# Latent attention: who copies the key projection out of PSUM

## The edit

In every step VectorE keeps the copy of the even k unit, and ScalarE takes the odd one, between its two high parts of the previous pair's context. The semaphore `k2_ok` becomes two, `k_even_ok` and `k_odd_ok`. In the part before the loop each of the two engines copies two of the first group's four units.

```diff
-        def k_units(p, b):
-            return 4 * (p // 2 + 1) + 2 * (p % 2) + b + 1
+        def k_units(p):
+            return 2 * (p // 2 + 1) + p % 2 + 1
...
 # TensorE, proj_v
-                                pe.wait_ge(k2_ok.handle, k2_ok.at(0, k_units(p - 1, b)))
+                                pe.wait_ge((k_even_ok, k_odd_ok)[b].handle, (k_even_ok, k_odd_ok)[b].at(k_units(p - 1)))
...
 # ScalarE
-                    def out_high(p):
-                        for r, bank in enumerate((ps_o, ps_p)):
+                    def k_copy(g, u):
+                        act.wait_ge(k2_pe.handle, k2_pe.at(0, 4 * g + (u + 1)))
+                        if s_pe.due(2 * g - 2):
+                            act.wait_ge(s_pe.handle, s_pe.at(2 * g - 2))
+                        nc.scalar.activation(kt[:, g % 2, 2 * u:2 * u + 2].rearrange("p j n -> p (j n)"), banks[1], ACT.Copy) \
+                            .then_inc(k_odd_ok.handle, 1)
+
+                    def out_high(p, halves):
+                        for r in halves:
+                            bank = (ps_o, ps_p)[r]
...
                     x_high(1)
+                    k_copy(0, 1)
+                    k_copy(0, 3)
                     c_high(1)
...
                         if has(p - 1):
-                            out_high(p - 1)
+                            out_high(p - 1, (0,))
+                        if more:
+                            k_copy(g + 1, 2 * i + 1)
+                        if has(p - 1):
+                            out_high(p - 1, (1,))
...
 # VectorE
-                    for u in range(4):
-                        k_copy(0, u)
+                    k_copy(0, 0)
+                    k_copy(0, 2)
...
                             softmax_sum(dve, sm, probs, p, p % 2)
-                        if more:
-                            k_copy(g + 1, 2 * i + 1)
                         if has(p - 1):
                             out_low(p - 1)
```

More of the change, by code:

```diff
@@ L221, in build @@
         sel_ok = count("sel_ok")
-        q2_pe, q2_ok, k2_pe, k2_ok, v2_pe = (
-            count(name, 2) for name in ("q2_pe", "q2_ok", "k2_pe", "k2_ok", "v2_pe"))
+        q2_pe, q2_ok, k2_pe, v2_pe = (count(name, 2) for name in ("q2_pe", "q2_ok", "k2_pe", "v2_pe"))
+        k_even_ok, k_odd_ok = count("k_even_ok"), count("k_odd_ok")
         v_half = count("v_half")
@@ L1819, in scores @@
                             pe.wait_ge(q2_ok.handle, q2_ok.at(0, 4 * g + 4))
-                            pe.wait_ge(k2_ok.handle, k2_ok.at(0, 4 * g + 4))
+                            pe.wait_ge(k_even_ok.handle, k_even_ok.at(2 * g + 2))
+                            pe.wait_ge(k_odd_ok.handle, k_odd_ok.at(2 * g + 2))
                         if sub_ok.due(p):
@@ L1887, in _ @@
                         if u >= 2:
-                            pe.wait_ge(k2_ok.handle, k2_ok.at(0, u - 1))
+                            pe.wait_ge((k_even_ok, k_odd_ok)[u % 2].handle, (k_even_ok, k_odd_ok)[u % 2].at(1))
                         proj_k(0, u)
@@ L2050, in k_copy @@
                             dve.wait_ge(s_pe.handle, s_pe.at(2 * g - 2))
-                        nc.vector.tensor_copy(kt[:, g % 2, 2 * u:2 * u + 2].rearrange("p j n -> p (j n)"), banks[u % 2]) \
-                            .then_inc(k2_ok.handle, 1)
+                        nc.vector.tensor_copy(kt[:, g % 2, 2 * u:2 * u + 2].rearrange("p j n -> p (j n)"), banks[0]) \
+                            .then_inc(k_even_ok.handle, 1)
                     def v_copy(p):
@@ L2126, in latent_attention @@
                 close(LG, eps_ok, rstd_ok, xt_pe, xhigh_ok, xlow_ok, chigh_ok, clow_ok)
-                close(PAIRS, aggr_ok, stat_ok, xn_ok, q2_pe, q2_ok, k2_pe, k2_ok, v2_pe, v_half, v_ok, s_pe, max_ok,
+                close(PAIRS, aggr_ok, stat_ok, xn_ok, q2_pe, q2_ok, k2_pe, v2_pe, v_half, v_ok, k_even_ok, k_odd_ok, s_pe, max_ok,
                       sub_ok, exp_ok, sum_ok, inv_ok, prob_ok, pt_pe, pt_ok, pv_pe, o_ok, d_pe, res_ok)
```

## The program it belongs to

```python
qn = layernorm(x, ln_q_g, ln_q_b)
q = qn @ Wq * scale
kv = media @ Wkv
k, v = jnp.split(kv, 2, axis=-1)          # 16 heads of 64 each
sim = jnp.einsum('bhid,bhjd->bhij', q, k)
sim = jnp.where(media_mask[:, None, None, :], sim, neg_inf)
attn = jax.nn.softmax(sim, axis=-1)
out = jnp.einsum('bhij,bhjd->bhid', attn, v)
x = x + jnp.tanh(attn_gate) * (out @ Wo)
```

## The kernel as it stood

| | |
|---|---|
| time, median of three (lowest to highest) | 2382.57 us (2380.17 to 2382.70) |
| profiled execution: time, span | 2377.41 us, 2375.6 us |
| busy over the span: PE, DVE, ACT, POOL | 93%, 59%, 48%, 28% |
| chain that ended last: PE, DVE, ACT | 82%, 5%, 3% |
| latent attention's score matmuls (L1834) | 970.4 to 1376.0 us |
| 50 us of that stage, 1250 to 1300 us: PE, PEld, DVE, ACT, POOL busy | 49.78, 41.02, 33.32, 22.37, 9.31 us |
| granted TensorE clock there | 1.00 of full speed |

### Its profile

How to read it: one execution, slowest core, us unless ns; L and a number is a source line. 1 busy time by engine, 2 the same in 40 slices (tenths; PEclk the granted TensorE clock), 3 DMA queues, 4 the chain that set the end, 5 groups by cost and what they waited for, 6 DMA issues and landing times.

```text
span 2375.6 us, 63756 instructions
## 1 busy us (share of the span) xinstructions
PE 2214.3 (93%) x24770; PEld 1803.3 (76%) x24771; DVE 1395.7 (59%) x2840; ACT 1131.5 (48%) x2617; POOL 653.6 (28%) x833
## 2 busy tenths in 40 slices
PE   8959999979969998899999969998999979989998
PEld 5638888856649997788888859887888866658998
DVE  6746666647763333666666655546666646774333
ACT  5755554437653333344444444535545426664333
POOL 2452222226642221111121110002222216652222
PEclk9979999979989999899999979998999989999999
DMA  7510000020022112100000010000000011011111
GB/s 227 80 19 16 16 16 16 16 75 25 29 81 63 60 58 91 49 2 2 2 2 2 2 37 1 0 7 15 14 16 16 16 47 51 29 39 52 57 58 42
DMA packets 78787, 85.87 MB, mean 36 GB/s; under 512 B 19939, under 2 KB 69680, under 8 KB 78416
## 3 DMA queue, kind: packets, MB, share of 16 engines
q1 hardware_dynamic: 57280, 43.64, 7.3%
q0 software_dynamic: 8368, 21.15, 2.6%
q10 hardware_dynamic: 12896, 17.64, 2.4%
HBM read 52.35 MB, written 21.40 MB: 31 GB/s over the span
## 4 chain that ended last, share of the span: by engine, by line
PE 82%; DVE 5%; ACT 3%; issue 2%; ACTq 1%; POOL 1%; DMA 0%; POOLq 0%; DVEq 0%; SPq 0%
PE ps_all L2225 3%; PE ps_all L2224 3%; PE ps_all L2223 3%; PE ps_all L1477 3%; PE ps_all L1077 3%; PE ps_all L1449 3%; PE ps_all L1000 3%; PE ps_all L1047 3%; PE ps_all L1001 3%; PE ps_all L1002 3%; PE ps_all L1061 2%; PE ps_all L2248 2%; PE ps_all L2250 2%; PE ps_all L2249 2%; PE ps_all L1093 2%; PE ps_all L2233 2%
## 5 line engine op out<-in xcount | busy, mean ns | idle before, releaser
L1242 POOL TENSOR_TENSOR s_kx<-s_qkt,const 128x512 f32<-128x512 f32 x128 | 131.6, 1048 | 437.7 <-ACT s_qkt L1172 437.7
L1600 POOL TENSOR_TENSOR c_kx<-c_qkt,const 128x512 f32<-128x512 f32 x128 | 130.6, 1037 | 111.4 <-ACT c_qkt L1543 111.2
L2223 PE MATMUL ps_all<-f_wh,f_xh 128*128 x396 | 154.3, 390 | 5.7 <-DVE f_xl L2371 5.7
L393 POOL TENSOR_TENSOR a_probs<-a_probs,a_sm 128x1024 f32<-128x1024 f32 x32 | 60.9, 1902 | 352.1 <-DVE a_sm L388 352.1
L1180 ACT ACTIVATE s_pt<-ps_all 128x512 f32<-128x512 f32 x128 | 69.7, 597 | 174.6 <-PE ps_all L1061 174.6
L2224 PE MATMUL ps_all<-f_wh,f_xl 128*128 x396 | 148.6, 375 | 0.0
L2225 PE MATMUL ps_all<-f_wl,f_xh 128*128 x396 | 148.5, 375 | 0.0
L2366 DVE SCALAR_TENSOR_TENSOR f_h<-ps_all,rstd,f_act_g 128x688 f32<-128x688 f32 x66 | 61.6, 934 | 143.3 <-PE ps_all L2225 129.6
L1944 ACT ACTIVATE self_w<-ps_all,a_q_bias 128x256 f32<-128x256 f32 x128 | 53.7, 471 | 189.7 <-PE ps_all L1788 189.7
L2248 PE MATMUL ps_all<-f_dh,f_hh 128*128 x396 | 116.9, 295 | 4.0 <-DVE f_hl L2381 4.0
L2287 ACT ACTIVATE f_act_g<-ps_all,rstd 128x688 f32<-128x688 f32 x66 | 55.2, 837 | 132.4 <-PE ps_all L2225 132.3
(11 more groups left out here) (319 smaller groups left out, 7336.1 us busy)
## 6 DMA issues: line engine op xcount, KB each, us to landing
s_v_swap<-s_v_own SPq DMA_DIRECT2D x128, 68.0 KB, 2.0
f_x_in<-x_sorted SPq DMA_DIRECT2D x66, 128.0 KB, 2.0
x_res<-x_sorted SPq DMA_DIRECT2D x66, 128.0 KB, 2.1
x_sorted<-x_res POOLq DMA_DIRECT2D x1, 4224.0 KB, 17.5
l_rows<-in_x SPq DMA_DIRECT2D x32, 128.0 KB, 5.2
x_res<-in_x SPq DMA_DIRECT2D x32, 128.0 KB, 6.2
x_res<-x_back SPq DMA_DIRECT2D x1, 3584.0 KB, 14.5
l_rows<-in_ctx SPq DMA_DIRECT2D x32, 64.0 KB, 6.1
```

The source lines that it names most:

```text
L1242: ins = nc.gpsimd.tensor_tensor(kx[:, p % 2, c], qkt[:, p % 2, 2 + c].rearrange("p (b k) -> p b k", b=2).unsqueeze(2) .broadcast_to([P, 2, ...
L1600: ins = nc.gpsimd.tensor_tensor(kx[:, p % 2, b], qkt[:, p % 2, 1, b * S:b * S + S].unsqueeze(1).broadcast_to([P, RH, S]), const[:, C_H8X:C ...
L2223: nc.tensor.matmul(bank, x_high, wh[:, w_at], start=(c == 0), stop=False)
```

## Measured

Change in run time: -0.21%.

| | before | after |
|---|---|---|
| median of 17 runs (lowest to highest) | 2382.57 us (2380.17 to 2386.26) | 2378.22 us (2373.09 to 2380.28) |
| ratio, 95% interval | | 0.9979 (0.9971 to 0.9986) |
| profiled execution: time, span | 2377.41 us, 2375.6 us | 2373.09 us, 2371.2 us |

The median fell by 4.35 us, 0.18%. The ratio says 0.21%, and its interval allows 3.3 to 6.9 us.

A forecast was written before the change was run, and what follows sets the result against it. The prediction took TensorE to bound the stage, with two short waits near each step's end. Some 3.8 us gained in the loop, less perhaps 0.5 us, gave about 3.3 us net: 2379.2 us, range 2375.5 to 2382.6.

The forecast's parts named there:

- first wait: In every step the v projection's second half waits for VectorE's odd k copy; removing this gives about 0.1 us.
- second wait: In even steps `dense` waits for the second low part; it was to start about 0.15 us earlier.
- loop's sum: Gain over 30 steps with k copies: 15 x 0.15 + 15 x 0.1, some 3.8 us.
- the start: Part before the loop: ScalarE's weight splits stand behind two copies, giving back perhaps 0.5 us.
- feared late high part: Second high part, behind a waiting k copy, reaches VectorE 0.35 us later; with the start costs 3.5 us: 2386 us.

## Looking back

### Why the predicted time was right, and which step of it failed

**The cause.** Near the end of every step TensorE waited for the copy of the odd key unit before the second half of the v projection. In even steps it waited again, before the output projection, for the low parts of the context, which stood behind that copy on VectorE. Moving the copy to ScalarE took the first wait away and shortened the second. Even steps went from 13.09 to 12.94 us and odd ones from 13.31 to 13.23 us, 3.4 us over 28 steps, and with the move made from step 1 on alone they were as short (366.04 us for the 28 in both traces) and the kernel 2.6 us faster, interval 0.5 to 4.5 us. A second part of the gain, 2.4 us in the traces, lies in the first two steps.

**The first wait.** The prediction put it at 0.1 us in every step. Measured: 0.08 us in odd steps, where it alone counts. It is that wait and not the load taken off VectorE: with the copy left on VectorE, but moved ahead of a reciprocal, odd steps took 13.22 us and even ones 13.11 us.

**The second wait.** The prediction let the second low part end 0.16 us earlier and the output projection of even steps start 0.15 us earlier, by a queue worked out copy by copy on ScalarE and VectorE. Measured from the first load of the v projection: low part 1.92 instead of 2.08 us, output projection 1.98 instead of 2.13 us, step 0.15 us shorter. That the output projection hung on the low parts is shown by ScalarE's copy put behind both high parts: the low parts then ended at 1.49 us, the output projection started at 1.87 us and even steps took 12.82 us.

**The loop's sum.** The prediction had 3.8 us for 30 steps; the trace shows 3.4 us in 28 of them. The feared late high part, which would have held up the output projection, did not come: ScalarE went from the key copy to the second high part without a gap.

**The step that failed: the start.** The prediction let the part before the loop give back 0.5 us, because ScalarE's weight splits now stand behind two copies. That delay is there: VectorE's first softmax maximum began 2.33 us after the first score matmul on the keys instead of 1.84, and the v projection of step 0 began 0.35 us later (6.40 instead of 6.05 us). But the start as a whole gained, where the term had it lose. The prediction took step 0 for a step like the others and put the wait that it alone has at nothing. In step 0 VectorE's odd copy stood behind the sum of the exponentials, which waited 1.28 us more for the load of the exponential's table, so that the two halves of the v projection lay 3.11 us apart. ScalarE's copy stands directly behind the exponentials: 1.98 us. So the start lost 0.35 us, gained 1.13 us by the shorter wait, and gained 1.6 us more because the granted clock, 0.66 over the 5 us from 980 us before, stayed at 1.00. From the first score matmul on the keys to the first residual add, the traces show 25.14 us before and 22.72 after, 2.4 us less. With the change made only before the loop and in step 0 the same stretch took 22.80 us, but on the whole kernel that was within the noise (ratio 0.9996, interval 0.9987 to 1.0004).

**Where luck comes in.** The forecast of 3.3 us less and the measured 4.35 us lie near each other although the start came out about 3 us away from its term. In the traces the parts named here make 5.8 us; that the medians show less is not something the prediction reckoned with.

**What stays open.** The interval of 3.3 to 6.9 us holds both 5.8 and 4.35 us, and each trace is one execution. The stage's end, in the three steps behind the 29th residual add, took 30.17 us before and 30.78 us after at a changing clock. That 0.6 us is no fixed price of moving the copy: with ScalarE's copy behind both high parts the same three steps took 30.19 us. Behind the stage the kernels are alike, and yet from the last residual add to the end the six traces took between 978.6 and 985.1 us. That spread of 6.5 us is larger than any gain looked for here. So the 3.4 us of the steps rest on steps that repeat within 0.03 us and on the kernel that has the change in them alone, while the 2.4 us of the start are seen in the traces and not confirmed on the whole kernel.

### What to carry to other kernels

Two engines at 59% and 48% (VectorE and ScalarE before) can still bound a step when TensorE waits for one of their instructions: what counts is which instruction stands ahead of the one waited for, so look for the copy that TensorE waits on and ask which engine can do it first. Count the instructions on each engine from a fixed event of the step; here that gave the step's gain to 0.02 us. Look at the first pass on its own, because it can hold waits that later passes don't have, here a copy behind a table load; and try the order on the receiving engine too: the copy put behind both high parts gave even steps of 12.82 us instead of 12.94, though the whole kernel doesn't tell the two orders apart.

### What the runs showed of the hardware

A pause of TensorE was followed by a further loss. In the kernel before, the first loads of the two halves of the v projection lay 3.11 us apart in step 0, against 1.98 us with the change. The granted clock was then 0.66 from 980 to 985 us, a mean of its two levels of 1.2 and 2.4 GHz, and the stretch from the scores of step 1 to the first residual add took 14.73 us instead of 13.09. The kernel with the change from step 1 on alone, with 3.12 us between the loads, had 0.82 and 0.84 in the two stretches of 5 us from 980 us and took 14.46 us. The kernel in which VectorE makes the odd copy ahead of the reciprocal, with 2.88 us between them, stayed at 1.00 and took 13.13 us. Each of these is one execution.

Loading the exponential's table took 1.28 us, and the exponential began 0.01 us behind it. The Trainium skill, ScalarE: Activation LUTs, What ACT_TABLE_LOAD costs, gives about 1283 ns for the load, and the trace agrees. It adds some 1380 ns of drain to every switch; here the load began 0.02 us after the listed end of ScalarE's work ahead of it (974.84 + 0.84 us), so the switch cost ScalarE 1.3 us and not 2.66.

ScalarE's copies, back to back, start about 0.1 us before the listed end of the one ahead (1239.71 against 1239.21 + 0.60), so the third of three ends 0.2 us sooner than a sum of their durations says. With the key copy put behind both high parts, that sum (1238.14 + 3 x 0.60) puts its end 0.99 us behind the first load of the v projection, later than VectorE's 0.89 before. It ended at 0.76 us, and odd steps, expected to lose their gain, kept it at 13.23 us.
